# The base-bias addition of a routed FFN kernel on POOL in place of DVE

### What is the reference?

```
y  = einsum('bct,bcd->bdt', x, W[cond])          # layer 0: mixing along the 32 tokens
x  = x + y @ W_base.T + b_base + lora_mixture(y) # top 2 of 8 low-rank experts
q  = adapter(x)                                  # layer 1: rank 16, one adapter per sequence
x  = x + sum of the top 4 of 16 experts (down(silu(gate q) * up q)) + shared expert
```

### What does the change do?

The addition leaves DVE's step and goes into POOL's step. On DVE it stood at a lag of one tile, behind `hwT_lo`. On POOL it stands at lag zero, behind `bd` of the same tile and ahead of the scatters; for the first tile POOL also waits for the small inputs.

```diff
@@ gpsimd, step(u, p)
                     pool.tensor_tensor(bd[:, p % 2, :, :], wrow[:, p:p + 1, :].broadcast_to([P, BPT, SEQ]),
                                        diag[:, :, :], ALU.mult).then_inc(s["bd_ready"], 1)
 
+                if live(u, p, U, NT):
+                    if isinstance(u, int) and U * u + p == 0:
+                        pool.wait_ge(s["small_in"], 16 * (BPT + 3))
+                    pool.wait_ge(s["yT_mm"], U * u + p + 1)
+                    pool.tensor_tensor(xt[:, p, :], xt[:, p, :], base_b_sb[:, :], ALU.add).then_inc(s["xb_ready"], 1)
                 v, w = back(u, p, 7, U)
                 if live(v, w, U, NT):
                     pool.wait_ge(s["w_ready"], U * v + w + 1)
@@ vector, step(u, p)
                     low(hwT_lo[:, :], HT[:, 0:P], hwT_hi[:, :], "hwT_lo")
 
-                    dve.wait_ge(s["yT_mm"], U * v + w + 1)
-                    dve.tensor_tensor(xt[:, w, :], xt[:, w, :], base_b_sb[:, :], ALU.add).then_inc(s["xb_ready"], 1)
                 v, w = back(u, p, -1, U)
```

### What does the profiler show before the change?

How to read it: one execution, slowest core, us unless ns; L and a number is a source line. 1 busy time by engine, 2 the same in 40 slices (tenths; PEclk the granted TensorE clock), 3 DMA queues, 4 the chain that set the end, 5 groups by cost and what they waited for, 6 DMA issues and landing times.

```text
span 779.3 us, 20747 instructions
## 1 busy us (share of the span) xinstructions
PE 732.8 (94%) x4320; PEld 618.3 (79%) x4321; DVE 486.9 (62%) x1896; ACT 349.8 (45%) x999; POOL 448.9 (58%) x412
## 2 busy tenths in 40 slices
PE   2999999999999998599799999989999999999998
PEld 2889999888887543288678888868888888888886
DVE  2668777777755487356356665646666666655666
ACT  2233323323232217356266666646666666653332
POOL 4437777777765478645375766656666666660000
PEclk9999999999999999799899999999999999999999
DMA  6734334334344796147497987968897988888876
GB/s 181 252 109 131 110 112 131 124 96 131 92 155 142 236 309 220 45 62 97 58 125 98 127 114 97 123 86 109 105 121 100 125 108 112 117 117 215 230 236 217
DMA packets 86729, 106.67 MB, mean 137 GB/s; under 512 B 41120, under 2 KB 44064, under 8 KB 84512
## 3 DMA queue, kind: packets, MB, share of 16 engines
q0 software_dynamic: 26688, 40.82, 38.6%
q1 hardware_dynamic: 57888, 55.58, 24.5%
q10 hardware_dynamic: 2112, 9.81, 3.7%
HBM read 48.36 MB, written 57.80 MB: 136 GB/s over the span
## 4 chain that ended last, share of the span: by engine, by line
PE 63%; POOL 15%; issue 12%; DMA 7%; DVE 1%; POOLq 1%; ACT 1%; SPq 0%; DVEq 0%; ACTq 0%
PE bank L662 60%; POOL q_rows L435 10%; DMA acc<-y_sb,tok_i 5%; POOL q_rows L443 3%; PE bank L833 2%; POOL bd L426 1%; DMA wrow<-in_cond_w,cidx 1%; DMA row_t<-t_rows 1%; POOL wrow L399 1%; PE bank L732 1%; POOL cidx L396 1%; DMA cond_i<-in_cond 0%; SPq L334 0%; DVEq L1187 0%; ACT sg L599 0%
## 5 line engine op out<-in xcount | busy, mean ns | idle before, releaser
L471 POOL DMA_INDIRECT acc<-y_sb,tok_i x144 | 231.2, 1606 | 146.9 <-DMA acc<-y_sb,tok_i 75.7
L662 PEld LDWEIGHTS bank<-qxT,m_tile 128*128 128x128 f32 x1152 | 151.1, 194 | 31.7 <-issue 18.3
L662 PE MATMUL bank<-qxT,m_tile 128*128 128x128 f32 x1152 | 156.1, 279 | 12.1 <-issue 10.7
L435 POOL DMA_INDIRECT q_rows<-rows,slot_i x128 | 128.8, 1007 | 56.8 <-issue 47.6
L662 PE MATMUL bank<-wd_hi,z_hi 128*128 (+1 forms) x352 | 154.5, 439 | 0.2 <-DVE z_lo L912 0.2
L634 ACT ACTIVATE y_sb<-bank,row_t 128x512 f32<-128x512 f32 x144 | 99.0, 687 | 123.0 <-PE bank L662 81.3
L662 PE MATMUL bank<-wd_lo,z_hi 128*128 (+1 forms) x352 | 140.3, 399 | 0.0
L662 PE MATMUL bank<-wd_hi,z_lo 128*128 (+1 forms) x352 | 140.1, 398 | 0.0
L1151 DVE TENSOR_TENSOR z<-sg,bank 128x256 f32<-128x256 f32 x176 | 74.1, 421 | 72.9 <-ACT sg L599 71.7
L599 ACT ACTIVATE sg<-bank 128x256 f32<-128x256 f32 x176 | 67.5, 383 | 72.6 <-PE bank L662 68.5
L1193 DVE CAST tok_i<-row_t 128x1 uint32<-128x1 f32 x144 | 22.1, 154 | 105.0 <-ACT y_sb L634 105.0
(11 more groups left out here) (144 smaller groups left out, 1243.2 us busy)
## 6 DMA issues: line engine op xcount, KB each, us to landing
stage<-in_gate_up ACTq DMA_DIRECT2D x9, 1024.0 KB
wd_raw<-in_down SPq DMA_DIRECT2D x34, 256.0 KB
xt<-in_x SPq DMA_DIRECT2D x32, 256.0 KB, 2.5
stage<-in_gate_up SPq DMA_DIRECT2D x8, 1024.0 KB
acc<-x SPq DMA_DIRECT2D x32, 256.0 KB, 3.2
m_all<-acc SPq DMA_DIRECT2D x32, 256.0 KB, 4.0
out<-m_all SPq DMA_DIRECT2D x32, 256.0 KB, 3.5
row_t<-q_rows SPq DMA_DIRECT2D x144, 10.0 KB
```

Of the source, the lines that this page charges most:

```text
L435: pool.indirect_dma_start(out=q_rows, out_offset=bass.IndirectOffsetOnAxis(ap=slot_i[:, w, k:k + 1], axis=0), in_=rows[:, w, k, :], in_off ...
L471: pool.indirect_dma_start(out=acc, out_offset=bass.IndirectOffsetOnAxis(ap=tok_i[:, p % U:p % U + 1], axis=0), in_=y_sb[:, p % U, :], in_o ...
L662: return pe.matmul(o, lhsT, rhs, start=start, stop=stop)
```

### What were the times without the change?

| what | value |
|---|---|
| time, median of 3 runs | 781.93 us (780.93 to 782.12) |
| span of the profiled execution | 779.3 us |
| PE busy | 732.8 us (94%) |
| DVE busy | 486.9 us (62%) |
| POOL busy | 448.9 us (58%) |
| ACT busy | 349.8 us (45%) |
| mean granted TensorE clock | 0.985 |
| chain that ended last | PE 63%, POOL 15%, issue 12%, DMA 7% |
| the bias addition on DVE | 32 instructions, 682 ns median, starts from 28.1 to 262.5 us |
| first scatter of POOL, last `bd` of POOL | 53.84 us, 235.10 us |
| POOL busy from 80 to 130 us | 36.86 us of 50 |

### Did it help?

Change in run time: +8.9%.

| | before | after |
|---|---|---|
| time, median | 781.76 us (780.93 to 782.12, 4 runs) | 851.32 us (850.96 to 852.28, 4 runs) |
| ratio to before | 1 | 1.0893, 95% interval 1.0862 to 1.0924 |
| span of the profiled execution | 779.3 us | 849.1 us |
| PE busy | 732.8 us (94%) | 747.3 us (88%) |
| DVE busy | 486.9 us | 484.8 us |

The kernel became 69.6 us slower.

A forecast was written before the change was run, and what follows sets the result against it. The prediction took POOL to set the first stage's tile period once scatters begin: 23 periods growing by 2.5 us make 57.5 us, about 2 us come back, so 781.9 + 55.5 gives about 838 us, range 828 to 852 us.

The forecast's parts named there:

- POOL sets the period, TensorE follows it: First stage, once scatters have begun: POOL, with hardly a gap, sets the tile period of 7.52 us; TensorE follows.
- Taking 0.68 us per tile from DVE buys nothing: First-stage step: DVE waits elsewhere in the step, so the 0.68 us taken from it gain no time.
- The addition takes 1.27 us on POOL: Between bd and the first scatter: the 128x512 addition takes 1.27 us, estimated from POOL's times for 128x128 and 128x1024.
- The wait is 1.25 us: Between bd and the addition: POOL idles about 1.25 us, signals included, until TensorE's 1.16 us product has read xt.
- Tiles 0 to 7 hide the cost, because POOL waits there for TensorE for over 3.5 us a step: Before scatters stand ahead of bd: POOL's waits of over 3.5 us a step hide the added wait and addition.
- About 2 us come back where TensorE folds expert weights into its idle time: Late first-stage period stretched by TensorE's folds of expert weights: these now fall into its idle time, returning about 2 us.
- The opposite: POOL's gaps take up the addition and the kernel ends at 779 us: First-stage step: POOL's gaps are slack, TensorE's order sets the step, yT_lo comes 0.68 us earlier; about 779 us; faster 0.02.

### Why was the prediction right in direction and range, and short by 13 us?

The forecast was 838 us (828 to 852); measured were 851.32 us, against 781.76 us before. The range held by 0.7 us, and that is luck in part: its upper side was left wide for a lower TensorE clock and for a slower POOL, while most of the miss came from the start of the stage, which the forecast took to cost nothing.

The main cause of the outcome: in the first stage POOL's program fills the period of a tile, and the change puts into it an addition that may start only when TensorE has multiplied the same tile, which TensorE does only when POOL has delivered `bd` just ahead. The period went from 7.58 to 10.29 us over 23 tiles, 62.4 of the 69.8 us between the profiled spans, made of 1.47 us of waiting and 1.29 us of adding. Another 10.3 us arise ahead of these periods, and 2.9 us come back behind them. With the addition kept on POOL but one tile later, so that it needs no wait, the kernel was only 26.7 us slower than before; the other 43 us are the place of the addition, not the engine. With that wait alone, and the addition left on DVE, it was already 62.8 us slower.

- *POOL sets the period, TensorE follows it.* Right for the period of `bd`. In the kernel before POOL's pieces add up to it, and late in the stage TensorE waits 0.26 us for `bd`. Up to tile 18 it didn't wait: its products started 7.18 us apart, at first 5 us behind their `bd` (66.05 against 60.80 us for tile 8), and it caught up with POOL's 7.5 us only then. With the addition on POOL and no wait the period went from 7.5 to 8.74 us.
- *Taking 0.68 us per tile from DVE buys nothing.* Right, within 3.4 us: with the addition on no engine the kernel took 0.9978 of before (0.9956 to 0.9999).
- *The addition takes 1.27 us on POOL.* Right: 1.29 us (median of 32), an interpolation between two lengths of the same operation on the same engine.
- *The wait is 1.25 us.* Right in most periods (1.29 us), short on average (1.47 us over 23). In 5 of them it was 1.8 to 2.2 us, where TensorE's clock had fallen in the gaps which the change itself had made; the range named that, the sum did not. That was worth about 4 us; all in all the 23 periods grew by 62.4 us, not by 57.5.
- *Tiles 0 to 7 hide the cost, because POOL waits there for TensorE for over 3.5 us a step.* This step failed, and it is the largest miss: the term was put at nothing, and `bd` of tile 8 came 10.3 us later. Waits of that size stood ahead of `bd` only in the steps of tiles 6 and 7 (3.86 and 3.65 us); before that `bd` waited up to 2.42 us for its gather, or not at all. And the idle time was no slack. It was the result of a lead: POOL prepared `bd` two tiles ahead of TensorE and then waited, and so the first scatters, which stand behind `bd` of tile 7 (45.72 us), could go out as soon as their rows were ready, at 53.84 us, while TensorE's product of tile 7 was still to come (58.87 us). The new wait takes the lead away: the first scatter stands behind that product and the addition and starts at 64.23 us. The product itself was 2.8 us late (61.64 us). That began at the first tile: its addition started 2.80 us behind `bd` (2.2 us until the product was done at 15.19 us, the rest for the small inputs, by 15.80 us) and took 1.27 us, so that a gather went out at 18.01 in place of 14.07 us and `bd` of tile 1 at 19.41 in place of 16.53 us. From the first scatter on POOL is full and never catches up. With a wait put into the steps of these tiles alone, and nothing else changed, `bd` of tile 8 came 8.35 us later and the kernel took 790.07 us (1.0079 of before, 6.0 us more), with the later periods at 7.5 us. The addition on POOL without its own tile's wait shifted that `bd` by 2.35 us (63.15 us).
- *About 2 us come back where TensorE folds expert weights into its idle time.* The size was near (2.9 us), the place was not: the period with the stalled scatters kept its stall, 1.86 us in place of 1.92, and the time came back behind tile 31, where before POOL had waited up to 5.32 us between groups of scatters.
- *The opposite: POOL's gaps take up the addition and the kernel ends at 779 us.* Excluded: with the addition on POOL one tile later the kernel was 26.7 us slower. But the idea has a core. With the wait alone, DVE adding as before, the kernel took 1.0788 of before, 62.8 us more, though a wait of 1.3 us in 23 periods (30 us) and the lost lead (6.0 us) make only about 36. POOL's scatter then starts 0.99 us after the product it waited for, in place of the 0.15 us that it needs after a POOL instruction of 1.29 us. An instruction of 0.45 us put into that gap left the scatter at 0.99 us and the 23 periods at 233.2 us (234.6 without it). So about 0.8 us of the 1.29 us of addition cost nothing when both stand behind a wait: they fall into time that the next indirect DMA would have taken before its start anyway. What POOL does in that time no trace shows; its preparation is the likely reading. The two costs overlap: 26.7 us for the addition alone and 62.8 us for the wait alone add up to 89.5 us, and 69.6 were measured for both; the difference is 20 us, and the hidden part of that time (0.99 less 0.15 us, 23 times) is 19 us. That the two agree so well is partly luck: the kernel with the wait alone also paid 8 us for a second scatter per tile that was mostly 0.3 to 0.5 us slower beside DVE's addition, had the lower clock in 7 periods in place of 5, and had a start that was 3.6 us earlier than the changed kernel's.

What stays open: where the 0.6% arise between the kernel with the wait alone and the one with a 0.45 us instruction behind the wait; and whether the low clock falls on the same tiles in every execution, as one trace of each kernel was read. Two kernels with the same program up to tile 8 started it 1.6 us apart, so parts of the start are known no better than that.

### What carries over to other kernels?

Before work moves to an engine with low average load (58% here), add up its program over one period of the stage in question, gaps at indirect DMAs included; if that sum is the period, everything put in is paid in full, once per tile. Ask next what the moved instruction waits for: a wait for a consumer of what the same engine has just produced turns two overlapping engines into a relay, and shifting the instruction by one tile gives that part back (43 of 69.6 us here). Idle time of an engine that runs ahead is a lead and not slack, if a later phase starts from that lead.

### What did the runs show of the hardware that was not expected?

- An indirect DMA on POOL that stands directly behind a wait started 0.99 us after the release, with or without a POOL instruction of 0.45 us between; behind an instruction of 1.29 us it started 0.15 us after that instruction's end (1.44 us after its start). The kernel before has the same pattern ahead of each gather: 0.85 us of idle time behind the copy of the index, which POOL waits for.
- In the kernel with the wait alone a second scatter that started while DVE added two SBUF tiles (0.68 us) took 1.15 to 1.45 us in place of 0.97. In the kernel after, where DVE has no such addition, a scatter that started during DVE's `yT_lo` subtraction, with one input in PSUM, took 0.97 us. The Trainium skill, page "SBUF — State Buffer", section "Who interferes with whom", says that a VectorE instruction with two SBUF inputs contends with a GpSimd instruction that reads SBUF, and one with at most one does not. The traces agree for `ohe` on DVE (two SBUF inputs), which ended with POOL's addition, 0.67 us in place of 0.17 us, and for the subtraction. The same section says that a `tensor_tensor` on VectorE was not seen to stall a DMA; here the scatters beside DVE's addition were slower by up to 0.48 us, and the measurement decides.
- From 80 to 230 us the mean granted clock of TensorE was 1.00 where it idled about 0.9 us in periods of 8.7 us (the addition one tile later), and 0.95 where it idled 2.6 to 2.8 us in periods of 10.15 us (the kernel after); there it fell in some periods and not in others with the same gaps before them.
